# Two transformer layers on one core: where the 64-row attention's latent rows are split, where its shift rows are made, and how gathered rows are summed

## The chip, the cores and the metric

The kernel runs on one core of a Trainium2 chip. The metric is the device time of one execution in microseconds (us), from the first to the last instruction. A core has five engines with queues of their own: TensorE (PE in the rows; PEld is its weight load), VectorE (DVE), ScalarE (ACT), GpSimd (POOL), and SyncE (SP), which here only starts transfers. They meet through semaphores alone.

## The reference

Two layers over x of 4 sequences x 1024 rows x 128. Each layer adds an attention and a mixture of experts, both on the normalised input:

```python
x  = L0_attn_x
xn = _layernorm(x)
x  = x + _L0_attn_ref(xn, ...) + _L0_ffn_ref(xn, ...)
xn = _layernorm(x)
x  = x + _L1_attn_ref(xn, ...) + _L1_ffn_ref(xn, ...)   # the change is in this _L1_attn_ref

# _L1_attn_ref: 16 heads, latent rank 64
latent    = einsum('btc,rc->btr', hidden_states, basis_w)
head_mats = 0.5 * (core + core.T) / 16 + (head_residual - head_residual.mean(0))
lt  = einsum('btr,hrs->bhts', latent, head_mats)
att = softmax(where(causal, einsum('bhts,bus->bhtu', lt, latent) / 8, -inf))
y   = att @ v                                            # 8 columns of v per head
y   = y @ o_w.T + o_b

# both mixtures: 8 experts, each row goes to its top 2, the two results are weighted and summed
```

## The kernel before

Every engine's program is written out by hand, and an engine runs its own list strictly in order. Layer 0 comes first (projections, routing, part of the attention, the mixture, the rest of the attention), then layer 1: projections, routing, group 0 of the attention, the mixture, groups 1 to 15 of the attention, the output projection. The change lies in layer 1's attention.

That attention handles 16 **groups** q = 0 to 15, of one sequence and four heads each. A group has 12 **steps** x = 0 to 11. A step of group q holds two **scores** (m = 0, 1, two heads each: TensorE at L1184 and L1190, then ScalarE's exponential at L1304), two **blocks** of group q + 1 (TensorE at L1150 and L1156, then VectorE's row maxima at L1374), and the product of the step before with the values (L1206). TensorE's list for a step is score 0, block 0, values, score 1, block 1; the last group has no blocks. Steps 0 and 8 to 11 (and 1 to 3) have causal masks, and steps 1 to 3 and 9 to 11 are narrower than 512 columns.

Behind some steps stands a **small use** (`small_uses`, L1023):

- *latent* (q, half): four matmuls make 128x1024 latent rows (L1134, L1135). ScalarE rounds them to half precision into `lt_hi` (L1295), and VectorE subtracts that from the full rows in PSUM and writes the rest to `lt_lo` (L1365). The blocks read `lt_hi`, the scores both.
- *shift* (q, half): VectorE turns the row maxima into shift rows (`prepare_shift`, L1376: L1381 for half 1, L1385, L1387), TensorE transposes them (L1166), VectorE copies them out (L1396), and SyncE loads them into `shift_rows`, which the scores read.
- *output* (q): TensorE transposes the finished rows (L1217), VectorE divides them (L1405, L1407).

Scores, blocks and small uses share three pairs of PSUM banks, in rotation. So each use first waits until the use three places before it is freed (`wait_for_banks`, L1120): a score by ScalarE's exponential, a block by VectorE's reduction, a latent by VectorE's subtraction, a shift by VectorE's copy, an output by VectorE's division.

The results of the second mixture lie in memory. GpSimd gathers them by indirect transfers (L355) into four tiles `gat`, two for a tile of 128 rows, as these come free. VectorE adds them to X, weighted, with `combine` (L991: L998 for the first row of a pair, L1003 for the second), two tiles of rows behind the last step of each of the groups 2 to 13, and four behind each of the groups 14 and 15. In groups 1 to 15 GpSimd does nothing else. Before the second mixture it has scattered the rows to the experts' slots (L342).

## Time and profile before

| what | value |
|---|---|
| time, median of 3 runs (lowest to highest) | 1438.79 us (1437.48 to 1440.51) |
| the profiled execution's own time | 1437.26 us |
| its span, first to last instruction | 1435.5 us |
| mean granted TensorE clock | 0.948 of full speed |
| busy: PE, DVE, ACT, POOL | 82%, 63%, 49%, 23% |

The rows further down come from this one execution, and count from the start of its span. An engine's busy share says little on a stage: a stage is read from the waits of the engine that ends last in it. A bracket behind an instruction of the rows is the time that its engine stood idle before it, and what released it.

### The profile page before, as it was taken

The page shows a single profiled execution, that of the slowest core. Times are in us where ns is not written, and L with a number is a line of the kernel's source. Part 1 is how long each engine was busy: PE and PEld are TensorE (multiplying, and loading weights), DVE is VectorE, ACT ScalarE, POOL GpSimd, SP SyncE. Part 2 cuts the span into 40 slices and gives each one's busy share as a digit, 9 for nine tenths or more (in the row PEclk, how much of TensorE's full clock was granted, in tenths as well). Part 3 has the DMA queues.
Part 4 walks back from the last instruction along what each step waited for, and adds up shares of the span by engine and source line. Part 5 has one row for each costly group of instructions (what it writes and reads, how often), then busy time and mean ns, then how long its engine had stood idle before and what let it go on. Part 6 is the DMA issues. An engine that isn't in the chain of part 4 may idle for free.

```text
span 1435.5 us, 33471 instructions
## 1 busy us (share of the span) xinstructions
PE 1180.5 (82%) x11723; PEld 694.3 (48%) x11724; DVE 909.3 (63%) x1772; ACT 708.5 (49%) x1343; POOL 336.8 (23%) x343
## 2 busy tenths in 40 slices
PE   5677799998976467799989888888888888888877
PEld 4455577775654222467653344333343333433335
DVE  6844587784758876566665666666666666666623
ACT  4455366665434215455554544554445454455444
POOL 1077544443772077200000011101111011110030
PEclk9889999999997658899999999999999999999988
DMA  9422121211111014122210000000000000000002
GB/s 297 200 92 92 47 58 55 58 55 32 48 49 47 4 51 135 50 61 62 61 46 5 2 9 9 9 2 9 9 10 9 2 9 9 9 9 2 9 24 59
DMA packets 66260, 64.80 MB, mean 45 GB/s; under 512 B 11984, under 2 KB 57624, under 8 KB 66032
## 3 DMA queue, kind: packets, MB, share of 16 engines
q1 hardware_dynamic: 55632, 37.16, 8.7%
q0 software_dynamic: 10528, 26.23, 5.6%
q8 instruction: 73, 1.20, 0.4%
q14 instruction: 27, 0.22, 0.1%
HBM read 33.86 MB, written 29.23 MB: 44 GB/s over the span
## 4 chain that ended last, share of the span: by engine, by line
PE 58%; issue 11%; DVE 11%; POOL 10%; ACT 7%; DMA 2%; DVEq 1%; SPq 0%; ACTq 0%; POOLq 0%
PE PS L1184 16%; PE PS L501 9%; POOL slots_in L342 9%; PE PS L1206 9%; PE PS L1150 4%; PE PS L524 4%; ACT arena L1304 3%; PE PS L512 3%; DVE arena L1365 2%; ACT arena L1295 2%; PE PS L526 2%; PE PS L489 1%; PE PS L1217 1%; DVE maxima L1374 1%; PE PS L1190 1%
## 5 line engine op out<-in xcount | busy, mean ns | idle before, releaser
L1374 DVE TENSOR_REDUCE maxima<-PS 128x2 f32<-128x1024 f32 (+3 forms) x384 | 365.6, 957 | 186.0 <-PE PS L1156 111.8
L1304 ACT ACTIVATE arena<-PS 128x1024 f32<-128x1024 f32 (+3 forms) x384 | 308.9, 810 | 336.7 <-PE PS L1190 211.5
L1184 PE MATMUL PS<-arena 64*128 64x512 f16 (+3 forms) x2304 | 257.5, 330 | 40.7 <-DVE arena L1365 40.0
L355 POOL DMA_INDIRECT gat<-slots_out,slot x64 | 60.4, 944 | 748.6 <-DVE X L1003 570.2
L1184 PEld LDWEIGHTS PS<-arena 64*128 64x128 f16 x2304 | 85.2, 95 | 224.4 <-issue 91.9
L1206 PE MATMUL PS<-arena 128*32 128x512 f32 (+3 forms) x1536 | 166.2, 505 | 3.3 <-ACT arena L1304 3.3
L501 PE MATMUL PS<-weights,xeT 128*128 x852 | 164.4, 330 | 4.2 <-issue 0.7
L342 POOL DMA_INDIRECT slots_in<-XN,slot x128 | 131.2, 1025 | 146.4 <-DVE slot L861 100.5
L1150 PE MATMUL PS<-arena 64*128 64x512 f16 (+3 forms) x768 | 130.9, 339 | 29.6 <-DVE arena L1365 15.6
L1184 PE MATMUL PS<-arena,shift_unit 64*128 64x512 f16 (+3 forms) x768 | 127.0, 327 | 0.0
L524 PE MATMUL PS<-weights,arena 103*128 (+1 forms) x497 | 98.5, 274 | 8.1 <-DVE ye L955 7.1
L501 PEld LDWEIGHTS PS<-weights,xeT 128*128 128x128 f16 x852 | 81.5, 98 | 44.6 <-issue 12.9
L328 POOL TENSOR_TENSOR arena<-arena 128x408 f32<-128x408 f32 x71 | 74.6, 1050 | 96.5 <-DVE arena L927 96.5
L927 DVE TENSOR_TENSOR arena<-PS,arena 128x816 f32<-128x816 f32 x71 | 71.5, 1007 | 39.0 <-PE PS L501 31.8
L947 DVE TENSOR_TENSOR arena<-PS,arena 102x512 f16<-102x512 f32 (+1 forms) x142 | 88.1, 620 | 4.5 <-ACT arena L670 3.1
L526 PE MATMUL PS<-weights,arena 102*128 (+1 forms) x497 | 90.2, 220 | 0.0
L614 ACT ACTIVATE arena<-PS,nmax 128x1024 f32<-128x1024 f32 x32 | 35.6, 1113 | 90.7 <-DVE rden L876 68.1
L512 PE MATMUL PS<-ident,arena 128*102 128x128 f32 (+1 forms) x497 | 78.2, 274 | 0.4 <-ACT arena L661 0.2
L1150 PEld LDWEIGHTS PS<-arena 64*128 64x128 f16 x768 | 42.7, 95 | 72.1 <-ACT arena L1304 28.5
L670 ACT ACTIVATE arena<-PS 102x512 f16<-102x512 f32 (+1 forms) x142 | 76.0, 535 | 2.7 <-PE PS L512 2.6
L355 POOL DMA_INDIRECT arena<-slots_out,slot x64 | 60.7, 949 | 37.5 <-issue 17.4
L1365 DVE TENSOR_TENSOR arena<-PS,arena 128x1024 f16<-128x1024 f32 x32 | 39.2, 1224 | 47.4 <-ACT arena L1295 47.4
(175 smaller groups left out, 1833.6 us busy)
## 6 DMA issues: line engine op xcount, KB each, us to landing
slots_in<-gat POOLq DMA_DIRECT2D x2, 4608.0 KB, 21.2
xe<-slots_in SPq DMA_DIRECT2D x142, 64.0 KB, 1.8
slots_out<-ye SPq DMA_DIRECT2D x142, 64.0 KB, 1.5
arena<-in_w_in SPq DMA_DIRECT2D x4, 816.0 KB
arena<-in_b_in SPq DMA_DIRECT2D x1, 3264.0 KB, 18.4
arena<-in_w SPq DMA_DIRECT2D x4, 704.0 KB, 4.1
X<-in_x SPq DMA_DIRECT2D x4, 512.0 KB, 6.4
slots_in<-XN,slot POOLq DMA_INDIRECT x128
```

The lines of the kernel that those rows point to most:

```text
L342: pool.indirect_dma_start(out=slots_in[l], out_offset=bass.IndirectOffsetOnAxis(ap=slot[l][c][:, n:n + 1], axis=0), in_=XH[:, n, :], in_of ...
L355: pool.indirect_dma_start(out=gathered_rows[l][:, 2 * (n % buffers) + c, :], out_offset=None, in_=slots_out[l], in_offset=bass.IndirectOff ...
L501: mm = pe.matmul(PS[:, 2 * k + c, 0:FW], xeT_parts[:, k, x, :], w_in_parts[l][w][:, bass.ds(e, 1), c * FW:(c + 1) * FW], start=((x, w) == ...
L512: mm = pe.transpose(PS[0:m, 5 + 2 * k, c * P:(c + 1) * P], hid[:, k, f:f + m], ident[:])
L524: pe.matmul(bank, hidT[0:with_bias, k, 0, c, :], w_dn_parts[l][0:with_bias, bass.ds(e, 1), c, :], start=(c == 0), stop=False)
L526: mm = pe.matmul(bank[:, D:2 * D], hidT[0:m, k, 1, c, :], w_dn_parts[l][0:m, bass.ds(e, 1), c, 0:D], start=False, stop=(c == len(chunks) - 1))
L947: dve.tensor_tensor(hidT[0:rows, k, 1, :, :].rearrange("p a b -> p (a b)"), PS[0:rows, 5 + 2 * k, 0:cols], hidT[0:rows, k, 0, :, :].rearra ...
L1150: mm = pe.matmul(PS[:, first + half, 0:width], lt_hi[rows, q % 2, i // 4, m, (i % 4) * P:(i % 4 + 1) * P], lat_hi[rows, b * SEQ + c * 512: ...
L1184: mm = pe.matmul(PS[:, first + half, 0:width], left[rows, keys] if n < 3 else left[rows, :], right[rows, q % 2, c, m, queries], start=(n = ...
L1206: mm = pe.matmul(PS[32 * h:32 * h + 32, 6 + c, lo - 512 * c:lo - 512 * c + width], v_flat[:, v0:v0 + 32], prob1[:, x % 2, h, 0:width], sta ...
L1304: act.activation(prob1[:, x % 2, 2 * m:2 * m + 2, 0:width], banks[:, :, 0:width], ACT.Exp, scale=RANK ** -0.5).then_inc(exp1_done, 1)
L1374: dve.tensor_reduce(maxima1[:, q % 2, :, m, column], banks[:, :, 0:width], AX.X, ALU.max).then_inc(aux_free, 1)
```

## The change

Three things change in layer 1's attention.

1. Latents from (2, 1) on are *pooled*: ScalarE copies the full rows out of PSUM to a buffer in SBUF, `lt_full`, and that frees the banks. GpSimd rounds the buffer into `lt_hi` and subtracts into `lt_lo`. VectorE has no part in them. The latents move ahead: half 1 from behind step 2 to behind step 0, half 0 from behind step 10 to behind step 7. Those before (2, 1) are split as before.
2. `prepare_shift` stands straight behind the reductions that it needs (steps 3 and 11), not at the shift's place. The shift of half 0 moves from behind step 5 to behind step 4; that of half 1 stays behind step 0, now after the latent.
3. `combine` in groups 2 to 15 becomes four single instructions, spread behind steps 1, 2, 3 and 5 (in groups 14 and 15 also 8, 9, 10 and 11). GpSimd's gathers stand at fixed places of its list, behind its splits.

```diff
@@ small_uses
-            return ([("shift", q, 1)] if x == 0 and q > 0 else []) + \
-                   ([("latent", q + 1, 1)] if x == 2 and q + 1 < NG else []) + \
+            return ([("latent", q + 1, 1)] if x == 0 and q + 1 < NG else []) + \
+                   ([("shift", q, 1)] if x == 0 and q > 0 else []) + \
                    ([("output", q - 1)] if x == 3 and q > 0 else []) + \
-                   ([("shift", q + 1, 0)] if x == 5 and q + 1 < NG else []) + \
-                   ([("latent", q + 2, 0)] if x == 10 and q + 2 < NG else [])
+                   ([("shift", q + 1, 0)] if x == 4 and q + 1 < NG else []) + \
+                   ([("latent", q + 2, 0)] if x == 7 and q + 2 < NG else [])
...
+        def pooled(use):
+            return use[0] == "latent" and use[1:] > (2, 0)
...
+        COMBINES = {}
+        for q in range(2, NG):
+            for i in range(2 if q >= NG - 2 else 1):
+                m = 2 * (q - 2) if q <= NG - 2 else 2 * (q - 1)
+                for step, x in enumerate(((1, 2, 3, 5), (8, 9, 10, 11))[i]):
+                    COMBINES[q, x] = (m + 2 * i, step // 2, step % 2)
@@ wait_for_banks
-                    pe.wait_ge(exp1_done if before[0] == "score" else aux_free, COUNT[before])
+                    pe.wait_ge(exp1_done if before[0] == "score" else lt_copied if pooled(before) else aux_free, COUNT[before])
...
+            def wait_for_latent(q, half, rest):
+                use = ("latent", q, half)
+                if pooled(use):
+                    pe.wait_ge(lt_split, 2 * COUNT[use] - (0 if rest else 1))
+                else:
+                    pe.wait_ge(aux_free, COUNT[use])
@@ latent_hi
+                if pooled(use):
+                    act.wait_ge(lt_made, COUNT[use])
+                    if COUNT[use] > 1:
+                        act.wait_ge(lt_split, 2 * COUNT[use] - 2)
+                    act.activation(lt_full, banks, ACT.Copy).then_inc(lt_copied, 1)
+                    return
@@ attention1_dve
+            def prepare_shift_at(q, x):
+                if x in (3, NS - 1):
+                    prepare_shift(q, 0 if x == 3 else 1)
...
+            def first_row(n, b):
+                dve.wait_ge(L[1]["gathered"][b], 32 * (n // 2 + 1))
+                dve.scalar_tensor_tensor(out=X[:, n:n + 1, :], in0=gat[:, 2 * b:2 * b + 1, :], scalar=w_top[1][0][:, n:n + 1],
+                                         in1=X[:, n:n + 1, :], op0=ALU.mult, op1=ALU.add).then_inc(L[1]["half_sum"], 1)
...
                     if q + 1 < NG:
                         block(q + 1, x, 0)
                         block(q + 1, x, 1)
+                        prepare_shift_at(q + 1, x)
                     if q == 0 and 1 <= x <= ROUNDS:
                         round_lo_dve(dve, 1, x - 1)
                     for use in small_uses(q, x):
                         small(use)
-                if q >= NG - 2:
-                    share = (NT - 2 * (NG - 4)) // 2
-                    for m in range(NT - share * (NG - q), NT - share * (NG - 1 - q), 2):
-                        combine(dve, 1, m, 0, 2)
-                elif q >= 2:
-                    combine(dve, 1, 2 * (q - 2), 0, 2)
+                    if (q, x) in COMBINES:
+                        m, part, t = COMBINES[q, x]
+                        if part == 0:
+                            first_row(m + t, t)
+                        else:
+                            second_row(m + t, t)
...
+        def attention1_pool(pool):
+            def split(q, half):
+                n = COUNT["latent", q, half]
+                pool.wait_ge(lt_copied, n)
+                pool.tensor_copy(lt_hi[:, q % 2, half, :, :], lt_full).then_inc(lt_split, 1)
+                pool.wait_ge(lt_split, 2 * n - 1)
+                pool.tensor_tensor(lt_lo[:, q % 2, half, :, :], lt_full, lt_hi[:, q % 2, half, :, :],
+                                   ALU.subtract).then_inc(lt_split, 1)
+            for q in range(1, NG):
+                for x in range(NS):
+                    for use in small_uses(q, x):
+                        if use[0] == "latent":
+                            split(use[1], use[2])
+                    if x == 5 and q == NG - 2:
+                        gather_pool(pool, 1, 2 * (q - 2) + 2, 2 * (q - 2) + 4)
+                    if x == 5 and q == NG - 1:
+                        gather_pool(pool, 1, NT - 2, NT)
+                    if x == NS - 1 and q < NG - 1:
+                        n = 2 * (q - 1) if q < NG - 2 else 2 * q
+                        gather_pool(pool, 1, n, n + 2)
```

`second_row` is `first_row` with the second tile and weight, behind a wait for the first sum. `gather_pool` is the loop over L355, for a range of tiles.

In TensorE's list before, behind step 2 of a group, a latent is followed by score 0 and block 0 of step 3; score 1 of step 3, the third use behind the latent, comes next after the values. The bracket names the semaphore that the instruction waits for, if any.

```order
L1134 MATMUL PS<-arena,heads_hl 128x512 [waits aux_free]
L1135 MATMUL PS<-arena,heads_hi 128x512
L1134 MATMUL PS<-arena,heads_hl 128x512
L1135 MATMUL PS<-arena,heads_hi 128x512
L1184 MATMUL PS<-arena 128x128 [waits exp1_done]
L1184 MATMUL PS<-arena 128x128 x5
L1184 MATMUL PS<-arena,shift_unit 128x128 x2
L1190 MATMUL PS<-key_mask,ident 128x64
L1190 MATMUL PS<-key_mask,ident 128x128 x2
L1190 MATMUL PS<-key_mask,ident 128x64
L1150 MATMUL PS<-arena 128x128 [waits aux_free]
L1150 MATMUL PS<-arena 128x128
```

In TensorE's list after, the same latent stands behind step 0 (lines 1163 and 1164 are the latents, 1195 the shift, 1213 and 1219 the scores, 1179 the blocks):

```order
L1163 MATMUL PS<-arena,heads_hl 128x512 [waits aux_free]
L1164 MATMUL PS<-arena,heads_hi 128x512
L1163 MATMUL PS<-arena,heads_hl 128x512
L1164 MATMUL PS<-arena,heads_hi 128x512
L1195 MATMUL PS<-identh,shift 32x128 [waits exp1_done,max_ready]
L1213 MATMUL PS<-arena 128x384 [waits aux_free]
L1213 MATMUL PS<-arena 128x384 x5
L1213 MATMUL PS<-arena,shift_unit 128x384 x2
L1219 MATMUL PS<-key_mask,ident 128x64
L1219 MATMUL PS<-key_mask,ident 128x128 x2
L1219 MATMUL PS<-key_mask,ident 128x64
L1179 MATMUL PS<-arena 128x384 [waits lt_copied]
```

The shift now stands between the latent and the scores of step 1; the third use behind the latent is block 0 of step 1, and it waits for ScalarE's copy alone, where before it was a score that waited for VectorE's subtraction.

In VectorE's list before, from step 6 of one group to step 0 of the next, these rows stand (L1374 the reductions, L1365 the subtraction, L998 and L1003 the sums, L1381 to L1387 the shift rows, L1396 the copy):

```order
L1374 TENSOR_REDUCE maxima<-PS 128x2 x10
L1365 TENSOR_TENSOR arena<-PS,arena 128x1024
L1374 TENSOR_REDUCE maxima<-PS 128x2 x2
L998 SCALAR_TENSOR_TENSOR X<-gat,w_top_0,X 128x128 x2
L1003 SCALAR_TENSOR_TENSOR X<-gat,w_top_1,X 128x128 x2
L1374 TENSOR_REDUCE maxima<-PS 128x2 x2
L1381 TENSOR_TENSOR maxima<-maxima 128x4x4
L1385 TENSOR_SCALAR shift<-maxima 128x2x8
L1387 SCALAR_TENSOR_TENSOR shift<-shift,maxima 128x2x8
L1396 COPY shiftT<-PS 32x128
```

In VectorE's list after, the same stretch and one step more reads (L1412 the reductions, L1419 to L1425 the shift rows, L1438 the copy, L1455 a first row):

```order
L1412 TENSOR_REDUCE maxima<-PS 128x2 x12
L1419 TENSOR_TENSOR maxima<-maxima 128x4x4
L1423 TENSOR_SCALAR shift<-maxima 128x2x8
L1425 SCALAR_TENSOR_TENSOR shift<-shift,maxima 128x2x8
L1412 TENSOR_REDUCE maxima<-PS 128x2 x2
L1438 COPY shiftT<-PS 32x128
L1412 TENSOR_REDUCE maxima<-PS 128x2 x2
L1455 SCALAR_TENSOR_TENSOR X<-gat,w_top_0,X 128x128
```

The shift rows are made before the two reductions of step 0 and not behind them, the subtraction is gone, and one sum stands behind step 1 in place of four behind step 11.

GpSimd's list before holds nothing but gathers in this stage. After, a piece of it reads (L1504 rounds, L1506 subtracts, L361 gathers):

```order
L1506 TENSOR_TENSOR arena<-arena 128x1024 [waits lt_split]
L1504 CAST arena<-arena 128x1024 [waits lt_copied]
L1506 TENSOR_TENSOR arena<-arena 128x1024 [waits lt_split]
L361 DMA gat<-slots_out,slot_0 128x128 [waits gat_used1]
L361 DMA gat<-slots_out,slot_1 128x128
```

Between two splits nothing stands but these gathers, four to a group.

## Rows read from the trace of the kernel before

**Rows 1.** Stretches: length; busy PE, PEld, DVE, ACT, POOL; granted clock; DMA share; GB/s.

```profile
746.73:792.27 45.54, 39.08 (x472) 17.28 (x474) 26.74 (x34) 22.12 (x27) 3.84 (x4) 0.96 0.03 9
...
1192.31:1236.76 44.45, 37.95 (x490) 17.13 (x486) 28.25 (x39) 22.06 (x28) 3.78 (x4) 1.00 0.03 8
...
1325.66:1368.12 42.46, 37.01 (x489) 16.83 (x483) 27.12 (x38) 21.05 (x27) 3.77 (x4) 1.00 0.03 8
1368.12:1414.00 45.88, 34.13 (x385) 14.74 (x379) 7.47 (x25) 20.57 (x28) 11.33 (x12) 0.89 0.07 18
```

**Rows 2.** TensorE in order of time, group 11: start, length, line, operands, [idle <-releaser].

```profile
1194.97 0.38 PE L1150 MATMUL PS<-arena 64*128 64x512 f16 x2
...
1197.34 0.22 PE L1166 MATMUL PS<-identh,shift 128*32 128x128 f16 x1 [1.90 <-DVE shift L1387]
...
1202.47 0.50 PE L1184 MATMUL PS<-arena 64*128 64x256 f16 x6
...
1203.30 0.39 PE L1134 MATMUL PS<-arena,heads_hl 128*128 128x512 f16 x1
...
1206.71 0.34 PE L1184 MATMUL PS<-arena 64*128 64x128 f16 x6 [1.25 <-DVE arena L1365]
...
1209.83 0.82 PE L1184 MATMUL PS<-arena 64*128 64x512 f16 x6
...
1214.18 0.38 PE L1150 MATMUL PS<-arena 64*128 64x512 f16 x2
1216.21 0.22 PE L1166 MATMUL PS<-identh,shift 128*32 128x128 f16 x1 [1.66 <-issue]
...
1219.42 0.38 PE L1150 MATMUL PS<-arena 64*128 64x512 f16 x2
1219.63 0.81 PE L1184 MATMUL PS<-arena 64*128 64x512 f16 x6
```

**Rows 3.** VectorE in order of time, the same group.

```profile
1195.48 1.23 DVE L1374 TENSOR_REDUCE maxima<-PS 128x2 f32<-128x1024 f32 x1 [0.23 <-PE PS L1156]
...
1205.43 1.22 DVE L1365 TENSOR_TENSOR arena<-PS,arena 128x1024 f16<-128x1024 f32 x1 [1.33 <-ACT arena L1295]
```

**Rows 4.** ScalarE in order of time, the same group.

```profile
1195.18 1.02 ACT L1304 ACTIVATE arena<-PS 128x1024 f32<-128x1024 f32 x1 [0.69 <-PE PS L1190]
1196.10 0.59 ACT L1311 ACTIVATE arena<-PS 128x512 f32<-128x512 f32 x1
...
1203.21 0.60 ACT L1304 ACTIVATE arena<-PS 128x512 f32<-128x512 f32 x1 [1.32 <-PE PS L1190]
1204.37 1.02 ACT L1295 ACTIVATE arena<-PS 128x1024 f16<-128x1024 f32 x1 [0.56 <-PE PS L1135]
...
1210.91 1.02 ACT L1304 ACTIVATE arena<-PS 128x1024 f32<-128x1024 f32 x1 [0.52 <-PE PS L1184]
```

**Rows 5.** GpSimd's groups by line: xcount | busy, mean ns | idle before.

```profile
L328 POOL TENSOR_TENSOR arena<-arena 128x408 f32<-128x408 f32 x71 | 74.6, 1050 | 96.5 <-DVE arena L927 96.5
...
L355 POOL DMA_INDIRECT gat<-slots_out,slot x64 | 60.4, 944 | 748.6 <-DVE X L1003 570.2 <-DMA slots_out<-ye 163.7 <-issue 14.6
L1098 POOL MEMSET arena<- 128x4096 f16 x1 | 3.5, 3511 | 0.1
```

**Rows 6.** Transfers: out<-in, queue, count, us from issue to landing.

```profile
gat<-slots_out,slot POOLq DMA_INDIRECT x64, 2.5
```

**Rows 7.** TensorE in order of time, group 15.

```profile
1377.85 0.26 PE L1166 MATMUL PS<-identh,shift 128*32 128x128 f16 x1 [7.21 <-issue]
...
1387.18 1.09 PE L1217 MATMUL PS<-ident,arena 128*128 128x128 f32 x8
```

**Rows 8.** A stretch of group 15, columns as in Rows 1.

```profile
1378.00:1382.00 4.00, 4.00 (x25) 1.24 (x26) 0.21 (x1) 0.81 (x1) 3.02 (x4) 0.50 0.18 51
```

**Rows 9.** VectorE in order of time, at the end of group 14.

```profile
1373.68 0.35 DVE L998 SCALAR_TENSOR_TENSOR X<-gat,w_top,X 128x128 f32<-128x128 f32 x1 [3.76 <-DMA gat<-slots_out,slot]
```

**Rows 10.** The chain that ended last, start of the second mixture: start, us, what.

```profile
587.23 1.95 DMA xe<-slots_in
```

More of the change, by code:

```diff
@@ L346, in route_pool, with gather_pool @@
                 moe_pool(pool)
-            pool.wait_ge(zeroed[1], 16)
-            for k in range(2):
-                pool.wait_ge(s["ye_stored"][k], 16 * ((NTILE + 1 - k) // 2))
-            for n in range(NT):
+                gather_pool(pool, 0, 0, NT)
+        def gather_pool(pool, l, first, end):
+            s = L[l]
+            if first == 0:
+                pool.wait_ge(zeroed[1], 16)
+                for k in range(2):
+                    pool.wait_ge(s["ye_stored"][k], 16 * ((NTILE + 1 - k) // 2))
+            for n in range(first, end):
                 buffers = len(s["gathered"])
@@ L1010, in two_layers @@
         (x_att1, aux_full, aux_free, lt_hi_done, score_done, exp1_done, pv1_done, oT_ready, max_ready, y_done, y_ready,
-         y_t, yT_ready, o_done, chain1, hm_ready, const1, passed_pe) = (
+         y_t, yT_ready, o_done, chain1, hm_ready, const1, passed_pe, lt_made, lt_copied, lt_split) = (
             S(n) for n in ("x_att1 aux_full aux_free lt_hi_done score_done exp1_done pv1_done oT_ready max_ready y_done "
-                           "y_ready y_t yT_ready o_done chain1 hm_ready const1 passed_pe").split())
+                           "y_ready y_t yT_ready o_done chain1 hm_ready const1 passed_pe "
+                           "lt_made lt_copied lt_split").split())
         shift_loaded = [S("shift_loaded0"), S("shift_loaded1")]
@@ L1049, in two_layers @@
                 COUNT[use] = n_scores
+            elif pooled(use):
+                n_pooled += 1
+                COUNT[use] = n_pooled
             else:
@@ L1086, in head_matrices_dve @@
             assert c[0] == HEAD_LINKS
+        COMBINES = {}
[4 more added lines that the diff above has]
+                    COMBINES[q, x] = (m + 2 * i, step // 2, step % 2)
+        assert sorted(m + t for m, part, t in COMBINES.values() if part) == list(range(NT))
         CONSTANTS = 8
@@ L1135, in latent_heads @@
                     mm = pe.matmul(PS[:, first + m, :], heads_hi[:, two_heads], lat_lo[:, cols], start=False, stop=True)
-                mm.then_inc(aux_full, 1)
+                mm.then_inc(lt_made if pooled(use) else aux_full, 1)
             def block(q, x, m):
@@ L1142, in block @@
                 if x in (0, 4) and m == 0:
-                    pe.wait_ge(aux_free, COUNT["latent", q, i // 4])
+                    wait_for_latent(q, i // 4, False)
                 b, _ = group_of(q)
@@ L1174, in scores @@
                 if x in (0, 4) and m == 0:
-                    pe.wait_ge(aux_free, COUNT["latent", q, c])
+                    wait_for_latent(q, c, True)
                     pe.wait_ge(shift_loaded[c], 32 * (q + 1))
@@ L1292, in latent_hi @@
                 use = ("latent", q, half)
+                _, banks = banks_of(use)
+                if pooled(use):
[4 more added lines that the diff above has]
+                    return
                 act.wait_ge(aux_full, COUNT[use])
-                _, banks = banks_of(use)
                 act.activation(lt_hi[:, q % 2, half, :, :], banks, ACT.Copy).then_inc(lt_hi_done, 1)
@@ L1358, in two_layers @@
         LATENTS = [use for use in ORDER if use[0] == "latent"]
+        POOLED = [use for use in LATENTS if pooled(use)]
         def attention1_dve(dve):
@@ L1362, in latent_rest @@
                 use = ("latent", q, half)
+                if pooled(use):
+                    return
                 dve.wait_ge(lt_hi_done, LATENTS.index(use) + 1)
@@ L1414, in small @@
                 if use[0] == "shift":
-                    prepare_shift(use[1], use[2])
                     copy_shiftT(use[1], use[2])
@@ L1422, in attention1_dve @@
                     block(use[1], use[2], use[3])
+                    if use[3] == 1:
+                        prepare_shift_at(use[1], use[2])
                 else:
```

8 lines of the change are left out of this document (7 added, 1 removed).

## Prediction

> **What bounds the kernel now.** I read the page's busy times first (the table above): TensorE leads with 82%. A share over the whole span says nothing on a stage, so the stretches of the attention come next. A full period, from the first score of a group to that of the next, is 44.45 us at full clock, of which TensorE is busy 37.95, VectorE 28.25, ScalarE 22.06 and GpSimd 3.78 [rows 1]. So TensorE has 6.5 us of pauses in each period, and the others far more. Groups 1 to 13 are such periods: 13, from 746.73 to 1325.66. Groups 14 and 15 end at 1368.12 and about 1414.
>
> TensorE's own rows, in order of time, tell where the pauses lie [rows 2]. Of the four long ones two are shifts (L1166): 1.90 us behind step 0 and 1.66 behind step 5. Each waits for the last reduction and then for the shift rows made behind it. The other two are scores that stand third behind a latent: 1.25 us in step 3 for the subtraction (L1365), and the same again in step 11. There the banks pass through ScalarE's copy, 1.02 us [rows 4], and then VectorE's subtraction, 1.22 us [rows 3].
>
> **The change, part by part, in one period.** I keep the old times and move TensorE's uses; t counts from the start of a group (1192.31 in group 11).
>
> *Pauses that go.* 1.90 + 1.66 + 2 x 1.25 = 6.06. The brackets count from the modelled end of the matmul before, so from start to start the pauses are longer: the block at 1219.42 is followed 0.21 later, but the block of the same shape at 1214.18 by its shift 2.03 later, which is a pause of 1.82 and not 1.66 [rows 2]. With about 0.11 more for each I take 6.5.
>
> *Waits that come.* The rotation of banks is the same, but other uses now stand third. I went through every step and found four places.
> - Step 0 now ends with latent and shift. Block 1 starts at t = 2.66 and its reduction ends at 1195.48 + 1.23, t = 4.40 [rows 2, 3]. The first score of step 1 now stands third behind it and starts at 4.46. Without a wait it would start at 4.07 (block 0.3, latent 0.96 as from 1203.30 to the next score, shift 0.15). Wait: 0.39.
> - ScalarE's copy of that latent stands behind the exponential that ends at 1196.20 and the output copy of 0.59 [rows 4]: it runs from about t = 4.29 to 5.31. Block 0 of step 1, third behind the latent, would start at 5.20 and starts at 5.37. Wait: 0.17.
> - The shift behind step 4 makes the first score of step 5 stand third behind score 1 of step 4. That score starts at 1209.83 and its exponential ends at 1210.91 + 1.02 = 1211.93 [rows 2, 4]. TensorE needs only 1.24 for score, block and shift. Wait: 0.92.
> - Steps 3 and 11 lose the latent ahead of them, so block 0 waits for the exponential of the step before: score at 1202.47, exponential to 1203.21 + 0.60 [rows 2, 4], against 1.15 of TensorE's work. Wait: 0.25, twice.
> Some waits of 0.1 to 0.2 for exponentials move between steps 5, 6 and 8 and cancel. Sum of what comes: 0.39 + 0.17 + 0.92 + 0.50 = 2.0. Net: 6.5 - 2.0 = 4.5 us a period, which then is 39.9.
>
> *What is hidden.* GpSimd's split has no row before. The nearest two are its product of two tiles, 1050 ns for 408 columns, 2.6 us for 1024, and a fill, 3511 ns for 4096 columns, 0.9 us for 1024 [rows 5]. I take 2.6 for rounding and 2.6 for subtracting: both read and compute, as the product does; a fill reads nothing. The full rows of half 1 are in SBUF at t = 5.3, so `lt_hi` stands at 8.1; the blocks of step 4 need it at 14.3: 6 us of cover. Half 0 is copied at about 29.5 and needed by the next group's first block at 40.9: 9 us. `lt_lo` is needed a group later. Behind a split stand GpSimd's next split and the four gathers, 0.94 us each [rows 5] with 0.3 between; they end near t = 40, land 2.5 us after their issue [rows 6], and VectorE wants the first at t = 48.8, behind step 1 of the next group. The sums on VectorE were and stay at 4 x 0.35 a period [rows 9]; in steps 1, 2, 3 and 5 a reduction waits for its block anyhow. ScalarE writes as many columns as before. SyncE's loads of shift rows keep their order and start earlier in the group; step 4 needs those of half 1 some 9 us behind the copy. Without the cover each microsecond of delay in a period costs 13.
>
> *Group 14* has no half 0 to make: one latent's pause less to lose. 6.5 - 1.36 goes, 1.7 comes: 3.5 less.
>
> *Group 15.* Here VectorE waits in `combine` for gathers, 3.76 us at one of them [rows 9], and only then makes the shift rows, so TensorE stands 7.21 us [rows 7]. Then it runs at half its clock, 1.2 of 2.4 GHz: 0.50 granted over 1378 to 1382, with 4.0 of 4.0 us busy [rows 8]. After the change these shift rows are made behind step 11 of group 14, ahead of every sum. The pause goes, and I expect the clock to stay up, as it does in the full periods, whose pauses stay below 2 us (1.00 in [rows 1]); at half clock the work of 1378 to 1382 takes 2.0 too long, and some follows until 1384. Against it stands 0.4 of waits for exponentials. 7.2 + 2.2 - 0.4 = 9.0. The gathers, now fixed behind steps 10 and 11 of group 14, land some 6 us into group 15; the output use that must follow them on VectorE comes 9.6 us into it (before: 1387.18, rows after the pause [rows 7]), so they are covered.
>
> *Group 0* changes too, and I cost it at nothing: the mixture behind it starts when GpSimd's scatter is done and the first rows are loaded (1.95 from 587.23) [rows 10], the chain runs through these, and no part of them moves. TensorE has long waited then; group 0 shows only if it ends past 589.2.
>
> **Sum.** 13 x 4.5 = 58.5, and 3.5 + 9.0: 71.0. The profiled execution's own time is 1437.26 (span 1435.5 and 1.8 around it): 1366.3. The median before is 1.5 higher, so against it I forecast 1367.
>
> **Rivals.**
> - *VectorE and GpSimd keep each other waiting.* A weighted sum reads two tiles from SBUF, and so does GpSimd's subtraction. If one holds the other out for a whole instruction, the sum behind step 1, due at t = 8.8, waits for the subtraction, which ends at 5.4 + 2.6 + 2.6 + 0.1 = 10.7. The reduction behind it then frees its banks at 11.8 and not at 9.8; the first score of step 3, due at 10.4, starts 1.4 later and takes over the 0.25 found above: 1.2 a period, 13 x 1.2 = 15.6, so 1383. At the fill's price for the rounding the subtraction ends at 9.0 and nothing is lost. No stretch of the trace has two such instructions side by side: the product of L328 ran beside VectorE's work on PSUM. 0.2.
>   The Trainium skill (SBUF — State Buffer, section Who interferes with whom) says just this: a VectorE instruction with two SBUF inputs contends with a GpSimd instruction that reads SBUF, and the later one blocks until the first ends. By that rule this rival holds; how much it costs hangs on the rounding. The skill (GPSIMD Engine Reference, Engine selection) puts one-input work there at about line rate; from that I estimate some 1 us for the rounding, and then the rule would cost nearly nothing here.
> - *The shifts don't get faster.* The turn behind step 4 may meet waits of the same size as the one that it had, for banks and not for maxima. Then only the latents gain: 2 x 1.36 - 0.56 - 0.5, some 1.7 a period, with group 14 and 15 as above: 1438.8 - 22 - 11 = 1405. Against it: the shift behind step 4 stands third behind a block that is reduced before the turn is due. 0.07.
> - *GpSimd is late, and the kernel slower.* Splits and gathers stand in one list. If rounding takes so long that step 4's blocks wait for it longer than the 4.5 us won, the time rises. That point is a rounding of 8.9 + 4.5 = 13.4 us, five times the product's price; at 20 us it would be 1439 + 13 x 6.6 - 12, 1513. Against it: VectorE runs such work at about half the product's time, and the list shows nothing loaded or switched between split and gather. 0.03.
>
> **How the numbers follow.** My forecast 0.65, the rivals 0.2, 0.07 and 0.03; the remaining 0.05 are gains above mine (fewer of the 2.0 us of new waits: without any 1341). The forecast's own range is 1358 to 1376. The whole range reaches up into the first rival and a little past it, 1356 to 1390. A change within 0.2% can't be told from none in this kernel. Faster by more: 0.96; within: 0.01; slower: 0.03.
>
> **What the profile after would show.** Periods of 39.9 us at full clock; no pause of TensorE in front of a shift above 0.1 us, and none behind a latent above 0.3; a pause of about 0.9 in front of the first score of step 5, released by an exponential; split instructions near 2.6 us each; in group 15 no pause of 7 us and no half clock. I am wrong if VectorE's sums grow beyond 0.35 us, or if TensorE waits for GpSimd.

## The result, and the profile of the changed kernel

The changed kernel takes 1371.4 us (median of 4 runs, 1367.1 to 1372.5), against 1438.6 of the kernel before beside it: a ratio of 0.9526, 95% interval 0.9503 to 0.9549. I had forecast 1367, and a range of 1356 to 1390. The rows below are of an execution of 1371.56 us, with a span of 1369.8.

The same stretches as in [rows 1], same columns: group 1, a full period, group 14, and group 15 to 0.75 us behind the last output, where the old stretch ended too.

```profile
755.24:794.68 39.44, 37.74 (x475) 16.95 (x477) 24.07 (x29) 22.27 (x27) 10.20 (x8) 1.00 0.04 10
1034.00:1073.89 39.89, 38.12 (x491) 17.09 (x487) 25.68 (x37) 22.11 (x28) 10.16 (x8) 1.00 0.03 9
1273.32:1312.26 38.94, 37.17 (x487) 16.89 (x483) 26.18 (x40) 21.08 (x27) 7.50 (x7) 1.00 0.04 9
1312.26:1348.68 36.42, 31.38 (x385) 13.88 (x379) 5.38 (x18) 20.36 (x28) 7.06 (x8) 1.00 0.06 16
```

A period is 39.89 us, with 1.77 of pauses where there were 6.5. Saved are 6.1 us in group 1, 4.56 in each of the 12 groups behind it (518.08 against 578.93 us from the first score of group 1 to that of group 14: 60.85), 3.5 in group 14, 9.5 in group 15, and 0.4 behind it. That is 74.2 us. Group 1 saves more than the others because the granted clock in it also rose, from 0.96 [rows 1] to 1.00. But group 1 starts 8.5 us later than before (755.24 against 746.73), and 74.2 - 8.5 = 65.7 is the difference of the two spans.

TensorE in order of time, one period, and then the start of group 15. Shown are all rows with a bracket, the shifts (L1195), and two other places where a block (L1179) comes late behind the mask product before it (L1219).

```profile
1038.03 0.22 PE L1195 MATMUL PS<-identh,shift 128*32 128x128 f16 x1
...
1038.45 0.66 PE L1213 MATMUL PS<-arena 64*128 64x384 f16 x6 [0.20 <-DVE maxima L1412]
...
1039.11 0.25 PE L1219 MATMUL PS<-key_mask,ident 64*128 64x64 bf16 x4
1039.35 0.34 PE L1179 MATMUL PS<-arena 64*128 64x384 f16 x2
...
1044.55 0.25 PE L1219 MATMUL PS<-key_mask,ident 64*128 64x64 bf16 x4
1044.99 0.23 PE L1179 MATMUL PS<-arena 64*128 64x128 f16 x2 [0.19 <-ACT arena L1339]
...
1050.11 0.23 PE L1195 MATMUL PS<-identh,shift 128*32 128x128 f16 x1
...
1051.08 0.82 PE L1213 MATMUL PS<-arena 64*128 64x512 f16 x6 [0.74 <-ACT arena L1339]
...
1072.61 0.23 PE L1179 MATMUL PS<-arena 64*128 64x128 f16 x2 [0.19 <-ACT arena L1339]
...
1314.71 0.23 PE L1195 MATMUL PS<-identh,shift 128*32 128x128 f16 x1
```

No shift has a bracket any more (before: 1.90, 1.66 [rows 2] and 7.21 [rows 7]), and no use waits for a subtraction. The waits that came are the small ones of the prediction; the one for ScalarE's copy (1039.35) has no bracket, since the modelled end of the row before it reaches that far. In group 15 the granted clock is 1.00, where it was 0.89 [rows 1].

GpSimd and VectorE in order of time, around the first split of that group:

```profile
1039.36 1.04 POOL L1504 CAST arena<-arena 128x1024 f16<-128x1024 f32 x1 [7.54 <-ACT arena L1327]
1040.47 2.13 POOL L1506 TENSOR_TENSOR arena<-arena 128x1024 f16<-128x1024 f32 x1
...
1041.90 0.96 DVE L1412 TENSOR_REDUCE maxima<-PS 128x2 f32<-128x768 f32 x1 [1.12 <-PE PS L1185]
1042.77 0.34 DVE L1455 SCALAR_TENSOR_TENSOR X<-gat,w_top,X 128x128 f32<-128x128 f32 x1
```

The split takes 1.04 + 2.13 us, not 2.6 + 2.6. The sum starts 0.17 us behind the end of the subtraction (1042.60), and takes its usual 0.34.

### The profile page after: what moved, and what is told of

It reads as the page before. It is cut to its first block, busy times and chain, and to the rows that moved or that the text cites. A ratio compares the mean times of both kernels' runs of the same rounds, so it can differ in the third digit from the quotient of the medians.

```text
span 1369.8 us, 33524 instructions
## 1 busy us (share of the span) xinstructions
PE 1179.5 (86%) x11723; PEld 694.2 (51%) x11724; DVE 875.0 (64%) x1745; ACT 709.2 (52%) x1343; POOL 428.8 (31%) x397
## 4 chain that ended last, share of the span: by engine, by line
PE 60%; POOL 11%; issue 9%; DVE 8%; ACT 7%; DMA 2%; DVEq 1%; SPq 0%; ACTq 0%; POOLq 0%
PE PS L1213 17%; PE PS L1235 10%; POOL slots_in L343 10%; PE PS L507 10%; ACT arena L1339 6%; PE PS L1179 4%; PE PS L530 4%; PE PS L518 3%; PE PS L532 2%; PE PS L495 1%; DVE maxima L1412 1%; PE PS L1246 1%; PE PS L1219 1%; POOL arena L361 1%; DMA arena<-slots_out,slot 1%
## 5 line engine op out<-in xcount | busy, mean ns | idle before, releaser
L1412 DVE TENSOR_REDUCE maxima<-PS 128x2 f32<-128x1024 f32 (+3 forms) x384 | 366.0, 958 | 205.0 <-PE PS L1185 140.8
L1504 POOL CAST arena<-arena 128x1024 f16<-128x1024 f32 x27 | 28.0, 1038 | 536.7 <-ACT arena L1327 536.7
L343 POOL DMA_INDIRECT slots_in<-XN,slot x128 | 136.8, 1069 | 148.4 <-DVE slot L867 100.3
L1179 PE MATMUL PS<-arena 64*128 64x512 f16 (+3 forms) x768 | 130.7, 338 | 39.1 <-DVE arena L1403 15.6
L1179 PEld LDWEIGHTS PS<-arena 64*128 64x128 f16 x768 | 41.7, 95 | 86.3 <-ACT arena L1339 42.7
L361 POOL DMA_INDIRECT gat<-slots_out,slot x64 | 61.1, 955 | 49.6 <-DVE X L1460 33.3
L361 POOL DMA_INDIRECT arena<-slots_out,slot x64 | 61.0, 953 | 37.4 <-issue 17.1
```

Source lines behind the costliest of these rows:

```text
L343: pool.indirect_dma_start(out=slots_in[l], out_offset=bass.IndirectOffsetOnAxis(ap=slot[l][c][:, n:n + 1], axis=0), in_=XH[:, n, :], in_of ...
L361: pool.indirect_dma_start(out=gathered_rows[l][:, 2 * (n % buffers) + c, :], out_offset=None, in_=slots_out[l], in_offset=bass.IndirectOff ...
L1179: mm = pe.matmul(PS[:, first + half, 0:width], lt_hi[rows, q % 2, i // 4, m, (i % 4) * P:(i % 4 + 1) * P], lat_hi[rows, b * SEQ + c * 512: ...
L1412: dve.tensor_reduce(maxima1[:, q % 2, :, m, column], banks[:, :, 0:width], AX.X, ALU.max).then_inc(aux_free, 1)
```

## The experiments

Twelve kernels, in three groups of four, each with runs of the kernel before beside it. Names with u_ are the changed kernel with one part undone; names with only_ are the kernel before with one part alone. "Between outputs" is the steady distance from one group's output to the next, read from VectorE's reciprocals; "first to last" is that from the first output to the sixteenth. Both leave out what lies ahead of the attention. "Last scatter" is the start of GpSimd's last scatter issue ahead of the second mixture, and the median length of one of the 128.

| kernel | median us (range) | ratio to before [95%] | between outputs | first to last | last scatter; one issue |
|---|---|---|---|---|---|
| before | 1435.8 to 1438.6 by group | 1 | 44.45 | 649.2 | 585.0; 958 ns |
| changed | 1371.4 (1367.1-1372.5) | 0.9526 [0.9503, 0.9549] | 39.89 | 579.6 | 593.0; 972 |
| u_latent | 1397.4 (1395.9-1398.1) | 0.972 [0.9694, 0.9746] | 42.36 | 611.8 | 584.2; 958 |
| u_shift | 1391.1 (1389.9-1392.3) | 0.9672 [0.9646, 0.9698] | 41.32 | 599.1 | 594.1; 972 |
| u_sums | 1381.0 (1380.8-1381.4) | 0.9604 [0.9579, 0.963] | 40.32 | 590.0 | 592.2; 972 |
| sum_in_split | 1371.0 (1370.3-1371.6) | 0.9533 [0.9508, 0.9558] | 39.97 | 580.6 | 592.5; 972 |
| only_shift | 1402.6 (1401.7-1405.0) | 0.9748 [0.9717, 0.9778] | 42.41 | 618.5 | 586.4; 958 |
| only_sums | 1428.0 (1425.0-1431.5) | 0.9936 [0.9912, 0.996] | 44.47 | 641.4 | 581.9; 958 |
| split_twice | 1368.7 (1365.0-1372.9) | 0.952 [0.9485, 0.9554] | 39.98 | 580.8 | 587.4; 969 |
| shift_at_7 | 1363.4 (1359.5-1365.0) | 0.9475 [0.945, 0.9499] | 39.45 | 574.8 | 586.7; 969 |
| only_latent | 1400.9 (1398.0-1402.5) | 0.9751 [0.9722, 0.9779] | 41.39 | 609.2 | 593.5; 969 |
| pooled_old_places | 1391.0 (1390.6-1391.9) | 0.9687 [0.9661, 0.9714] | 41.51 | 600.2 | 591.1; 969 |
| idle_split | 1395.1 (1393.4-1396.9) | 0.9714 [0.9686, 0.9743] | 42.37 | 611.8 | 584.6; 958 |
| after_again | 1368.8 (1363.5-1372.0) | 0.9522 [0.949, 0.9554] | 39.89 | 579.6 | 593.3; 969 |

**u_latent.** The latents are split by ScalarE and VectorE again, behind steps 2 and 10 (the edit of the two places is that shown at pooled_old_places; GpSimd's list leaves the splits out).

```diff
-            return use[0] == "latent" and use[1:] > (2, 0)
+            return False
```

> The changed kernel with the latents as before: split by VectorE out of PSUM, behind steps 2 and 10; shift rows and sums stay changed. My account (pauses behind latents were bank waits): two pauses of 1.36 come back, the waits of 0.39 and 0.17 behind step 0 and twice 0.25 go, a wait of 0.84 comes in front of step 1 (score 0 then stands third behind score 1 of step 0). Period 42.3 instead of 39.9, 13 x 2.4 + 1 = 32, so about 1403. Rival (what counts is that VectorE is relieved of 1.22 us twice a period, 2.4 of its 28): no pause comes back, since VectorE is not full, and the time stays within 3 us of 1371.

The attention loses 2.47 us a group and 32.2 in all, as my account had it. TensorE's waits in one period, what for, in total, times, longest:

```profile
PE PS L1213 <- DVE arena L1403: 2.5, 2, 1.3
PE PS L1213 <- ACT arena L1339: 1.4, 2, 0.7
```

The two pauses for VectorE's subtraction are back (1.25 each). The time lies 6 us under my figure, mainly because the scatter ahead of the attention ends earlier than in the changed kernel (584.2 against 593.0), which is taken up further down.

**u_shift.** Shift rows made at the shift's place, that of half 0 behind step 5.

```diff
-                   ([("shift", q + 1, 0)] if x == 4 and q + 1 < NG else []) + \
+                   ([("shift", q + 1, 0)] if x == 5 and q + 1 < NG else []) + \
@@ small
+                    prepare_shift(use[1], use[2])
                     copy_shiftT(use[1], use[2])
...
-                        prepare_shift_at(q + 1, x)
```

> The changed kernel with the shift rows made at the shift's place again, that of half 0 behind step 5; latents and sums stay changed. My account: behind step 0 the turn waits for the reduction and the three small instructions, 0.6 to 0.8 later than now; behind step 5 the pause of 1.8 comes back and the 0.92 in front of step 5 goes. Period 41.6, 13 x 1.7 = 22, about 1393; group 15 keeps its gain, as the sums no longer stand ahead. Rival (the turn waits for banks, not for maxima): within 5 us of 1371.

1391. The pauses at the shifts are back, 1.66 behind step 5 and 0.90 behind step 0. The second was 1.90 before: the latent that now stands between step 0 and this shift covers about 1 us of it. So rival two, that the shifts gain nothing, falls.

**u_sums.** `combine` behind the last step, as before.

```diff
-                    if (q, x) in COMBINES:
-                        m, part, t = COMBINES[q, x]
...
+                elif q >= 2:
+                    combine(dve, 1, 2 * (q - 2), 0, 2)
```

> The changed kernel with the gathered rows summed behind the last step again, four in a row, eight behind groups 14 and 15. My account: the sums hold up VectorE for 1.4 us at the start of a group, the latent behind step 0 waits 1.0 longer for block 0's reduction, and in the end step 1 starts 0.75 later, 12 x 0.75 = 9; in group 15 the shift rows are made ahead of the sums, but their copy stands behind the waits for gathers, so a pause of about 5 us and a low clock come back: 7 more. About 1387. Rival (sums never mattered but for the one pause in group 15, and that goes with the early shift rows): 1371.

1381, 10 us and not 16. Each group loses 0.43: four sums in a row stand between the reductions of step 11 and those of the next step 0, and TensorE waits 0.5 at the latent. In group 15 the wait is not the whole 7.2, since the shift rows are now made ahead of the sums, and only the copy that follows TensorE's shift still stands behind them:

```profile
1326.62 0.50 PE L1213 MATMUL PS<-arena 64*128 64x256 f16 x6 [4.32 <-DVE shiftT L1438]
```

**only_shift** and **only_sums.** The same edits the other way round, in the kernel before:

```diff
-                   ([("shift", q + 1, 0)] if x == 5 and q + 1 < NG else []) + \
+                   ([("shift", q + 1, 0)] if x == 4 and q + 1 < NG else []) + \
@@ small
-                    prepare_shift(use[1], use[2])
                     copy_shiftT(use[1], use[2])
...
+                        prepare_shift_at(q + 1, x)
```

```diff
-                elif q >= 2:
-                    combine(dve, 1, 2 * (q - 2), 0, 2)
...
+                    if (q, x) in COMBINES:
+                        m, part, t = COMBINES[q, x]
```

> The kernel before with the early shift rows alone (prepared straight behind the reductions of steps 3 and 11, the shift of half 0 behind step 4). If the parts simply add (rival): the saving is what undoing it cost in the changed kernel, 1.43 us a group (41.32 against 39.89 between outputs) and 20 us in all, so about 1418. By my account of the pauses: 2.1 us a group times 13 and 2 in group 15, about 1409, since the pause at a shift is hidden partly by a wait at the same place once the latents are early. On the scatter that stands ahead of the attention: if the 972 ns issues come with GpSimd's splits in the program, this kernel has the 958 ns of the kernel before and its attention starts as early; if they vary from program to program without such a cause, either may show.

> The kernel before with the single-step sums alone. By my account only group 15 gains: the 7.2 us pause of TensorE at its first shift and the half clock behind it, about 9 us, so about 1429. Rival: nothing, 1438, if the pause moves to the prepare_shift that still stands at the shift's place. Rival: 13 times 0.43 us more (what undoing the sums cost a group in the changed kernel, 40.32 against 39.89), about 1423. Scatter: 958 ns an issue if the slow issues come with GpSimd's splits.

only_shift saves 30.8 us from first to last output, though undoing it cost 19.5: 2.04 a group, where my account had 2.1, and 4.2 from the fourteenth output to the fifteenth (42.4 us against 46.6), where it had 2. only_sums saves 9.5 at the same place (37.1 us) and nothing a group; its first distance is 1.3 longer, so that 7.9 is left in all. The size of the forecast's step on group 15 holds: it had 9.0.

**only_latent.** The pooled latents alone, at their new places: the changed kernel with the edits of u_shift and u_sums together.

> The kernel before with the pooled latents at their new places alone (GpSimd's splits, behind steps 0 and 7); shift rows and sums as before. If the parts add: the distance between two outputs 44.45 less the 2.47 us that undoing it cost, 41.98, and first to last output 649.2 - 32.2 = 617. If the three share pauses, as only_shift suggests (30.8 us by itself, 19.5 when undone): 39.89 + 1.43 + 0.43 = 41.75 or more, and first to last output about 610. I take 41.8 and a time of about 1402. Scatter: 969 to 972 ns an issue if the slow issues come with GpSimd's splits.

41.39 between outputs, and 40.1 less than before from first to last. Its waits in one period:

```profile
PE PS L1195 <- issue: 1.7, 1, 1.7
PE PS L1195 <- DVE shift L1425: 1.0, 1, 1.0
PE PS L1179 <- ACT arena L1339: 0.4, 2, 0.2
```

The subtraction is gone from the list, and the shift behind step 0 waits 1.0 where it waited 1.9. Alone, the three parts save 40.1 + 30.8 + 7.9 = 78.8; together 69.7; undone singly they cost 32.2 + 19.5 + 10.4 = 62.1. They share pauses: the latent and the early shift rows, each by itself, shorten the wait at the shift behind step 0 (0.97 and 0.60 are left of 1.90). And in group 15 the early shift rows alone save 4.2, the sums alone 9.5, all three 10.4. In only_latent, group 15 still has the pause of 7.22, and a granted clock of 0.50 behind it:

```profile
1343.20:1347.20 4.00, 4.00 (x25) 1.24 (x27) 0.21 (x1) 0.81 (x1) 3.09 (x4) 0.50 0.18 51
```

That is [rows 7, 8] again, so neither the latents nor their places do anything for group 15.

**sum_in_split.** In groups 2 to 13 the first sum stands between the two reductions of step 1, which is inside GpSimd's subtraction, and not behind step 1.

```diff
                         block(q + 1, x, 0)
+                        if x == 1 and 2 <= q < NG - 2:
+                            first_row(COMBINES[q, x][0], 0)
                         block(q + 1, x, 1)
...
-                    if (q, x) in COMBINES:
+                    if (q, x) in COMBINES and not (x == 1 and q < NG - 2):
```

> The changed kernel with the first sum of groups 2 to 13 between the two reductions of step 1, where GpSimd's subtraction runs (from about 6.4 to 8.5 us into the group; the sum would start at 6.7). If VectorE and GpSimd hold each other out: the sum starts or lasts some 1.8 us longer in these 12 cases, the second reduction of step 1 ends near 9.8 and score 1 of step 2 waits about 0.3: 3 to 4 us more in all. If they don't: 0.34 us for each of these sums, 1371 unchanged.

Neither was right as a whole. GpSimd and VectorE in order of time, the same place:

```profile
1039.33 1.04 POOL L1506 CAST arena<-arena 128x1024 f16<-128x1024 f32 x1 [7.54 <-ACT arena L1327]
1039.79 0.96 DVE L1412 TENSOR_REDUCE maxima<-PS 128x2 f32<-128x768 f32 x1 [1.30 <-PE PS L1185]
1040.45 2.13 POOL L1508 TENSOR_TENSOR arena<-arena 128x1024 f16<-128x1024 f32 x1
1040.66 2.07 DVE L1455 SCALAR_TENSOR_TENSOR X<-gat,w_top,X 128x128 f32<-128x128 f32 x1
1042.65 1.54 DVE L1412 TENSOR_REDUCE maxima<-PS 128x2 f32<-128x768 f32 x2
```

The sum lasts 2.07 us where it took 0.34, and ends 0.15 behind the end of the subtraction. GpSimd is not slowed, and a reduction of VectorE, which reads PSUM, runs beside GpSimd's rounding and subtraction at its usual 0.96. So GpSimd's subtraction does lock VectorE's sum out. But a group gets only 0.08 us longer. Two reductions in a row follow at once (1.54 us, x2), and the second score of step 2, which needs the banks of the first of them, starts at 1043.65, where it starts at 1043.60 in the changed kernel.

**split_twice.** GpSimd does every split twice, 3.2 us more.

```diff
                 pool.wait_ge(lt_copied, n)
+                pool.tensor_copy(lt_hi[:, q % 2, half, :, :], lt_full).then_inc(lt_extra, 1)
+                pool.wait_ge(lt_extra, 2 * n - 1)
+                pool.tensor_tensor(lt_lo[:, q % 2, half, :, :], lt_full, lt_hi[:, q % 2, half, :, :],
+                                   ALU.subtract).then_inc(lt_extra, 1)
+                pool.wait_ge(lt_extra, 2 * n)
```

> The changed kernel with GpSimd's split done twice into the same rows, 3.2 us more for each of the 27; VectorE's and TensorE's lists as they are. If nobody waits for GpSimd: 1371. If a subtraction of GpSimd holds up a sum of VectorE that starts inside it (sum_in_split showed 2.07 us for a sum of 0.34), the sums behind step 1, and perhaps step 2, now fall into the second round of the split and last 1 to 2.5 us, the time goes up by no more than that a group: 1371 to 1398, and I take 1376, since TensorE is some tenths of a us ahead there. If the rounding holds sums up as well as the subtraction does, sums that begin inside it are long too; if not, they last 0.34. Scatter: 972 ns an issue.

39.98 a group: nobody waits for GpSimd, and its split has over 3 us of cover. The two engines in order of time, the second round of a split and the two sums:

```profile
1036.84 1.04 POOL L1510 CAST arena<-arena 128x1024 f16<-128x1024 f32 x1
1037.96 2.13 POOL L1512 TENSOR_TENSOR arena<-arena 128x1024 f16<-128x1024 f32 x1
...
1036.95 1.07 DVE L1456 SCALAR_TENSOR_TENSOR X<-gat,w_top,X 128x128 f32<-128x128 f32 x1
...
1039.32 0.93 DVE L1456 SCALAR_TENSOR_TENSOR X<-gat,w_top,X 128x128 f32<-128x128 f32 x1
```

The first sum starts inside a rounding and ends 0.14 us behind it; the second ends 0.16 behind the subtraction. So the rounding, which reads one tile, holds VectorE off as well. 1368.7 can't be told from the changed kernel's 1371.4 (the intervals overlap). Of the two profiled executions this one has the longer attention and the earlier end of the scatter (587.4 against 593.0).

**pooled_old_places.** The latents stay pooled, but stand behind steps 2 and 10 as before.

```diff
-            return ([("latent", q + 1, 1)] if x == 0 and q + 1 < NG else []) + \
-                   ([("shift", q, 1)] if x == 0 and q > 0 else []) + \
+            return ([("shift", q, 1)] if x == 0 and q > 0 else []) + \
+                   ([("latent", q + 1, 1)] if x == 2 and q + 1 < NG else []) + \
...
-                   ([("latent", q + 2, 0)] if x == 7 and q + 2 < NG else [])
+                   ([("latent", q + 2, 0)] if x == 10 and q + 2 < NG else [])
```

> The changed kernel with the pooled latents put back behind steps 2 and 10: the engine changed, the places not. If the gain of the latents (2.47 us a group) is that ScalarE's copy frees the banks and VectorE has nothing to do: about 40.2 us a group, 1376. If the early place is what matters, since the split lasts longer than the two steps that are left to it: TensorE waits for lt_hi at the first block of the next step 0 and of step 4, 41.5 us or more a group, 1392 or more. I take 40.4 and 1378. Scatter: 969 to 972 ns an issue.

41.51 a group, 1391: the figure of the second case, but by another mechanism. TensorE waits for no rounding. VectorE, then GpSimd, then TensorE, each in order of time, at the shift rows of half 0 (from 1056) and of half 1 (from 1084):

```profile
1056.34 1.98 DVE L1425 SCALAR_TENSOR_TENSOR shift<-shift,maxima 128x16 f16<-128x16 f16 x1
...
1084.77 1.99 DVE L1423 TENSOR_SCALAR shift<-maxima 128x16 f16<-128x16 f32 x1
...
1056.13 2.16 POOL L1506 TENSOR_TENSOR arena<-arena 128x1024 f16<-128x1024 f32 x1
...
1084.56 2.17 POOL L1506 TENSOR_TENSOR arena<-arena 128x1024 f16<-128x1024 f32 x1
...
1059.11 0.82 PE L1213 MATMUL PS<-arena 64*128 64x512 f16 x6 [0.92 <-DVE XN L1449]
...
1088.25 0.22 PE L1195 MATMUL PS<-identh,shift 128*32 128x128 f16 x1 [1.24 <-DVE maxima L1412]
```

Two instructions of `prepare_shift`, 16 elements a row and 0.17 us each in the changed kernel, last 1.99 and 1.98: they start inside a subtraction (1056.13 to 1058.29, 1084.56 to 1086.73) and come out behind it. What stands behind them is late by that: TensorE stands 1.24 at the one shift, and 0.92 for the division that follows the other on VectorE. The period is 1.62 us longer. This is the lock again, now on a chain that TensorE waits for: 20 us in all. The first case, which I took (1378), missed by 13.

**shift_at_7.** The shift of half 0 goes behind step 7, after the latent.

```diff
-                   ([("shift", q + 1, 0)] if x == 4 and q + 1 < NG else []) + \
-                   ([("latent", q + 2, 0)] if x == 7 and q + 2 < NG else [])
+                   ([("latent", q + 2, 0)] if x == 7 and q + 2 < NG else []) + \
+                   ([("shift", q + 1, 0)] if x == 7 and q + 1 < NG else [])
```

> The changed kernel with the shift of half 0 moved from behind step 4 to behind step 7, after the latent. By my account the wait of 0.74 us a group at the score behind step 4 (for ScalarE's exponentials, which the shift's place in the rotation of banks brings nearer) goes, and 0.2 to 0.3 us come where the latent and the shift stand together: 0.46 us a group less, about 1365. Rival: ScalarE sets the pace there and the wait only moves to the next score, 1371. Scatter: 972 ns an issue.

1363.4, and 39.45 a group: the 0.74 at the score behind step 4 is gone, and a group is 0.44 shorter, where I had 0.46. From first to last output that is 4.8 us; the rest of the 8 us to the changed kernel is the earlier end of the scatter (586.7 against 593.0). It is the fastest of all kernels here (its interval, 0.945 to 0.9499, ends below that of the changed kernel, 0.9503 to 0.9549).

**idle_split** and **after_again** are about the scatter. The first is u_latent with small splits at the end of GpSimd's list, the second the changed kernel once more.

```diff
             attention1_pool(pool)
+            for i in range(27):
+                pool.tensor_copy(idle_hi[:, 0:32], idle_full[:, 0:32]).then_inc(S("idle"), 1)
...
+                pool.tensor_tensor(idle_hi[:, 32:64], idle_full[:, 0:32], idle_hi[:, 0:32], ALU.subtract).then_inc(S("idle"), 1)
```

> The kernel u_latent (latents back on VectorE) with 27 pairs of a GpSimd rounding and a GpSimd subtraction of 128x32 at the very end of GpSimd's list, behind its last gather, whose results nobody reads. The attention is that of u_latent, 42.36 us a group, and the time 1397. Scatter, which stands long before them: if the slow issues (969 to 972 ns against 958) belong to programs with GpSimd's splits whatever they work on, they are there too, and the attention starts 1.5 to 8 us later; if they come from something that the splits of the attention do, 958 ns.

> The changed kernel once more, beside the others on one chip: 39.89 us a group and 1371 us. Scatter: 969 to 972 ns an issue; the start of the attention may lie anywhere between 585 and 594 us if the long issues vary from run to run.

Both attentions are as expected, 42.37 and 39.89 us a group, at 1395.1 and 1368.8. The scatter's code stands ahead of all that was changed and is the same in every kernel. Yet in the profiles of the five kernels without pooled latents one issue takes 958 ns and the last starts at 581.9 to 586.4; in those of the nine with them it takes 969 to 972 and the last starts at 586.7 to 594.1. idle_split belongs to the first kind, so it isn't that GpSimd's program holds roundings and subtractions.

## Why the prediction came out as it did

- **The period: right in size.** 39.89 against 39.9. Of the pauses that go, each was seen to come back when its part was undone. Those that come must be measured as the forecast measured them, from start to start; the brackets (0.20, 0.74, 0.19) count from modelled ends and are shorter. A shift is followed 0.15 later where nothing waits (1216.21 to 1216.36 in the kernel before), and such a mask product 0.08 later. So 0.39 was 0.27, 0.17 was 0.16, 0.92 was 0.82, and the two of 0.25 were 0.36 each: 1.97 in all, where I had 2.0. Group 1 saved 6.1 and not 4.5, with the clock's part, so the 13 periods gave 60.9 and not 58.5.
- **Groups 14 and 15: right in size, the second by more than the cause that I gave.** 3.5 and 9.5 against 3.5 and 9.0. I had the pause go because the shift rows are made ahead of the sums. By themselves these early rows save 4.2 (only_shift); where the sums stay four in a row, TensorE still stands 4.32 behind the copy of the shift (u_sums). The spread sums alone save the 9.5 (only_sums).
- **The split: hidden as said, mis-sized.** I took 2.6 + 2.6 from the product's row [rows 5]; it is 1.04 + 2.13. The Trainium skill (GPSIMD Engine Reference, Engine selection) has one-input work there at about line rate, from which I had estimated some 1 us; the trace agrees, 1.04.
- **The first rival: right in mechanism, nothing in price.** sum_in_split and pooled_old_places show the lock; in the changed kernel the sum behind step 1 misses the subtraction by 0.17 us, in 13 groups alike. That is luck: by the 2.6 + 2.6 of my own sum it would have started 1.9 us inside (8.8 against 10.7). What that would cost at this place no run shows; in sum_in_split, where it stands one block earlier, it is 0.08 a group. In split_twice two sums do start inside, and that costs 0.09 a group where I had 1.2. The Trainium skill (SBUF — State Buffer, Who interferes with whom) says that whoever issues first holds the shared port pair for its whole instruction, that VectorE work with two SBUF inputs contends with a GpSimd instruction that reads SBUF, that `tensor_scalar` can contend in a mode that uses both ports, and that a reduction never does. The trace agrees: 2.07 for 0.34, 1.99 for 0.17, and 0.96 as always.
- **The other two rivals fell.** The early shift rows alone are worth 30.8 us, and 3.2 us more of GpSimd work per split moved the period by 0.09.
- **What failed: "Group 0 changes too, and I cost it at nothing".** I took the scatter and the mixture for fixed because no part of them moves. They came 8.5 us later. Without that the time would have been about 1363, and the forecast 4 us too high in place of 4 too low: this error and the saving in the attention, 74.2 and not 71.0, partly hid each other. In the profiled executions 5.7 us of it lie ahead of the first product of layer 0's mixture (176.75 against 171.03), ahead of every changed instruction. The 128 issues of the two scatters, 64 ahead of each mixture, shortest, median and longest, and extent, before and after:

```profile
L342 POOL DMA_INDIRECT slots_in<-XN,slot x128: 954/958/2549, 73.8 to 585.0; - x128
```

```profile
L343 POOL DMA_INDIRECT slots_in<-XN,slot x128: 967/972/2650, 73.9 to 593.0; - x128
```

  14 ns for each of 128 are 1.8 us. Busy time beyond 128 medians went from 8.6 to 12.4 (131.2 and 136.8 in all), and the gaps between issues from 45.9 to 48.1: 1.8 + 3.8 + 2.2 = 7.8 of the 8.0. The middle term is the lock once more, in the other direction: the issues that begin within one of VectorE's 16 conversions of weights lie 8.1 us above the median in all before, and 12.3 after. VectorE and then GpSimd, layer 0 of the changed kernel:

```profile
96.36 1.86 DVE L316 TENSOR_TENSOR weights<-arena,weights 128x1632 f16<-128x1632 f32 x1 [3.33 <-ACT weights L311]
...
103.15 1.86 DVE L316 TENSOR_TENSOR weights<-arena,weights 128x1632 f16<-128x1632 f32 x1 [3.33 <-ACT weights L311]
...
96.42 2.65 POOL L343 DMA_INDIRECT slots_in<-XN,slot x1 [0.30 <-issue]
...
103.20 2.65 POOL L343 DMA_INDIRECT slots_in<-XN,slot x1 [0.30 <-issue]
```

  and of the kernel before:

```profile
90.22 1.86 DVE L315 TENSOR_TENSOR weights<-arena,weights 128x1632 f16<-128x1632 f32 x1 [1.92 <-ACT weights L310]
...
97.00 1.89 DVE L315 TENSOR_TENSOR weights<-arena,weights 128x1632 f16<-128x1632 f32 x1 [3.33 <-ACT weights L310]
...
90.36 2.55 POOL L342 DMA_INDIRECT slots_in<-XN,slot x1 [0.30 <-issue]
...
98.26 1.45 POOL L342 DMA_INDIRECT slots_in<-XN,slot x1 [0.31 <-issue]
```

  The conversion reads two tiles of SBUF. An issue that begins just behind its start (0.06 and 0.14) lasts 1.6 to 1.7 us longer; one that begins 1.26 into it, 0.5 longer. In the stretch shown the changed kernel has the first three times running (the third at 109.98), the kernel before once, at 90.36, and then the second twice (again at 105.07). So the lock stood in the trace before: it shows no sum beside a subtraction, as the rival says, but it does show GpSimd held by a VectorE instruction with two tiles. What adds the 14 ns and the 2.2 us of gaps stays open. The 14 ns go with the pooled latents in 14 of 14 profiles, and the idle splits rule out that such instructions in GpSimd's list are enough.

## What to carry to other kernels

Work given to GpSimd is cheap while VectorE reads PSUM, and dear when it meets VectorE's small SBUF work on a chain that TensorE waits for (here 1.62 us a group); so choose its place by what VectorE does in those 3 us, not by the cover of the result alone. Parts that each remove a pause at one place don't add: price them together. And a stretch ahead of the change is fixed only as far as runs of that stretch repeat; here its end moved by a tenth of the gain.

## What the runs showed that I had not expected

- A VectorE instruction of 16 elements a row can take 1.99 us in place of 0.17 beside a GpSimd subtraction, and a GpSimd transfer issue 2.65 in place of 0.97 beside a VectorE instruction: the lock works both ways, by who starts first.
- With a pause of 4.32 us in group 15 (u_sums) the granted clock behind it was 0.58 over 4 us, and with one of 7.22 (only_latent) 0.50; with pauses of 1.90 and 1.66 (the kernel before [rows 1, 2]) a period stays at 1.00.
